# Opening of a one-core graph-network kernel: first loads in order of need on two queues, weights split straight from their raw copies, layers 2 and 3 split among the first stages

**Trace summary.** One profiled execution on the slowest core, in us unless ns is written; L12 is line 12 of the kernel. 1 busy time (PEld: TensorE's weight loads), 2 busy tenths in 40 slices (PEclk: granted clock), 3 DMA queues, 4 the chain that ended last, 5 costly groups with the idle time before them and its releaser, 6 DMA issues.

```text
span 2503.7 us, 48215 instructions
## 1 busy us (share of the span) xinstructions
PE 2399.7 (96%) x16007; PEld 1702.9 (68%) x16104; DVE 2022.2 (81%) x7199; ACT 2027.2 (81%) x4202; POOL 1681.0 (67%) x1610
## 2 busy tenths in 40 slices
PE   2699999999999999999999999999999999999995
PEld 2477767777677766777767776777767776677764
DVE  3777788878888788878887888887898878888867
ACT  2577788878887888888888888887888888888876
POOL 2355676667876678666776668666787667866674
PEclk8699999999999999999999999999999999999997
DMA  5111131213211222111321123211321122211121
GB/s 167 50 26 18 43 89 30 39 31 77 68 39 26 56 73 64 22 39 45 79 62 33 32 48 96 35 39 30 77 69 39 27 56 74 63 31 30 40 51 64
DMA packets 299274, 129.89 MB, mean 52 GB/s; under 512 B 210960, under 2 KB 297744, under 8 KB 299024
## 3 DMA queue, kind: packets, MB, share of 16 engines
q1 hardware_dynamic: 299024, 126.81, 21.3%
HBM read 59.66 MB, written 16.78 MB: 31 GB/s over the span
## 4 chain that ended last, share of the span: by engine, by line
PE 82%; DVE 6%; ACT 5%; POOL 4%; issue 2%; SPq 1%; DMA 1%; another core or an unknown queue 0%; DVEq 0%; POOLq 0%; ACTq 0%
PE psY L527 35%; PE psH L513 30%; PE psG L492 6%; PE psG L513 4%; PE psT L486 2%; PE psT L479 2%; PE psT L587 1%; PE psG L587 1%; ACT psH L693 1%; PE psH L463 1%; ACT rr L671 1%; ACT ghi L693 1%; ACT xs L671 1%; POOL rb L1214 1%; POOL xs L1191 1%
## 5 line engine op out<-in xcount | busy, mean ns | idle before, releaser
L527 PE MATMUL psY<-w2h,ghi 128*128 128x256 f16 x3072 | 837.4, 273 | 5.5 <-DVE rr L873 3.3
L527 PE MATMUL psY<-w2h,glo 128*128 128x256 f16 x3072 | 837.3, 273 | 0.0
L527 PE MATMUL psY<-w2l,ghi 128*128 128x256 f16 x3072 | 837.3, 273 | 0.0
L693 ACT ACTIVATE ghi<-psH,b1col 128x512 f16<-128x512 f32 x672 | 464.9, 692 | 308.3 <-PE psH L513 296.1
L863 DVE TENSOR_TENSOR glo<-psH,ghi 128x512 f16<-128x512 f32 x672 | 458.3, 683 | 253.2 <-ACT psH L693 252.9
L513 PE MATMUL psH<-hth,w1h 128*128 128x512 f16 x1344 | 509.8, 379 | 9.3 <-DMA htl<-nhl 5.8
L513 PE MATMUL psH<-htl,w1h 128*128 128x512 f16 x1344 | 509.9, 379 | 0.0
L513 PE MATMUL psH<-hth,w1l 128*128 128x512 f16 x1344 | 509.9, 379 | 0.0
L693 ACT ACTIVATE psH<-psH,b1col 128x512 f32<-128x512 f32 x672 | 446.4, 664 | 0.0
L527 PEld LDWEIGHTS psY<-w2h,ghi 128*128 128x128 f16 x3072 | 300.6, 98 | 101.2 <-DVE glo L863 7.3
L527 PEld LDWEIGHTS psY<-w2l,ghi 128*128 128x128 f16 x3072 | 300.6, 98 | 94.5
(11 more groups left out here) (176 smaller groups left out, 4708.3 us busy)
## 6 DMA issues: line engine op xcount, KB each, us to landing
xin<-in_x_dram SPq DMA_DIRECT2D x32, 512.0 KB, 3.8
x<-in_x_dram SPq DMA_DIRECT2D x32, 512.0 KB, 5.0
out_dram<-ob SPq DMA_DIRECT2D x30, 512.0 KB, 2.9
adjin<-in_adj_dram SPq DMA_DIRECT2D x33, 256.0 KB, 3.9
adj<-in_adj_dram SPq DMA_DIRECT2D x30, 256.0 KB, 3.3
glo<-in_L_gnn_W_dram SPq DMA_DIRECT2D x3, 1024.0 KB, 5.0
ghi<-in_L_gnn_W_dram SPq DMA_DIRECT2D x3, 1024.0 KB, 5.0
hth<-nhl SPq DMA_TRANSPOSE x96, 3.2
```

Source lines behind the costliest of these rows:

```text
L527: last = pe.matmul(psY[b // 2][:, b % 2 * D:(b % 2 + 1) * D], g[:, c, b * P:(b + 1) * P], w[:, l, c, :], start=(c == 0 and n == 0 and b % ...
L693: last = act.activation(dst, bank[:], ACT.Gelu, bias=b1col[:, layer(k), m:m + 1], scale=1.0 / WSCALE)
```

**Starting point.**

- median of 3 runs: 2504.99 us (2504.34 to 2505.41)
- the profiled execution: 2505.46 us, span 2503.7 us
- TensorE matmul busy over the span: 96%
- VectorE, ScalarE, GpSimd busy over the span: 81%, 81%, 67%
- 60 to 98 us: TensorE, VectorE, ScalarE busy, granted clock: 15.70, 28.03, 12.59 of 38 us, 0.50
- 130 to 160 us: TensorE, VectorE, ScalarE busy, granted clock: 29.95, 23.58, 24.12 of 30 us, 1.00
- issue of the transposes (hth) of stages 1 to 4: at 112.13, 134.06, 157.71 and 181.37 us
- one low part of a weight matrix (VectorE, L827): 2.29 us
- scaling of one W1 (ScalarE, L663): 2.19 us
- the product for the L1 scores (TensorE, L471): 3.42 us, at 33.48 us

**Computes.**

```python
def _L0_gnn_ref(x, adj, attn_w, attn_b, W1, b1, W2, b2, g1, beta1, g2, beta2):
    mask = adj.astype(jnp.float32) + jnp.eye(n, dtype=jnp.float32) > 0
    for l in range(3):
        si = x @ attn_w[l, :d]
        sj = x @ attn_w[l, d:]
        scores = si[:, :, None] + sj[:, None, :] + attn_b[l]
        scores = jnp.where(scores >= 0, scores, 0.2 * scores)
        scores = jnp.where(mask, scores, -jnp.inf)
        attn = jax.nn.softmax(scores, axis=-1)
        agg = jnp.einsum('bij,bjd->bid', attn, x)
        h = layernorm(x + agg, g1[l], beta1[l])
        ff = jax.nn.gelu(h @ W1[l] + b1[l], approximate=False) @ W2[l] + b2[l]
        x = layernorm(h + ff, g2[l], beta2[l])
    return x

h = jnp.maximum(_layernorm(x, axis=-1), 0.0)      # x: (128, 128, 256)
x = x + _L0_gnn_ref(h, adj, ...)
h = jnp.maximum(_layernorm(x, axis=-1), 0.0)
x = x + _L1_gnn_ref(h, adj, W, a1, a2)            # attention with W, a1, a2, then elu
return x
```

**Change tried.** The nodes of the first four groups and the edges of the first four are loaded into buffers of their own, in order on SyncE's queue; ScalarE's queue takes the attention row, the columns of g1 and beta1, W1 of layers 1 and 2, W2 of layer 1 and three broadcast rows. Each set has its own semaphore. The raw weights stay as loaded: ScalarE writes the scaled high part, and VectorE forms the low part as raw times scale minus high. Layer 1 is split in the windows -2, -1 and 0; W1 and W2 of layer 2 in the windows 1 and 2, of layer 3 in the windows 4 and 5. The products with beta1 go to the windows -3, -1 and 2, that for the L1 scores to window 3. `score_shift`, `fold_scores` and parts of the making of rows move to later windows too.

```diff
-    def prepared(it, k):
-        return [k - FIRST] if isinstance(it, int) and it == 0 and k < FIRST + L else []
+    def first(it, k):
+        return isinstance(it, int) and it == 0 and k < PER
+    def landed(it, s):
+        return 16 * (it * SLOTS + s + 1 - SLOTS)
...
-        stage_w = [g[:].rearrange("p a b -> p (a b)").bitcast(F32) for g in (ghi, glo)]
-        consts_in = sem("consts_in")
-        stage_in = [sem(f"stage_in{i}") for i in range(2)]
+        first_adj = [adjin[:], adj1[:], le1[:].bitcast(I32), lpts[:].bitcast(I32)]
+        raw1 = [[flat(wide(glo, 0)), flat(wide(glo, 1))], [flat(x1[0][:]), flat(x1[1][:])],
+                [flat(ob[0][:]), flat(ob[1][:])]]
+        raw2 = [[flat(wide(ghi, 0)), flat(wide(ghi, 1))], [flat(x1[2][:]), flat(x1[3][:])],
+                [flat(x1[0][:]), flat(x1[1][:])]]
+        w1_in = [sem(f"w1_in{l}") for l in range(L)]
+        w2_in = [sem(f"w2_in{l}") for l in range(L)]
+        first_in = [sem(f"first_in{i}") for i in range(SLOTS)]
+        edges_in = [sem(f"edges_in{i}") for i in range(SLOTS)]
+        attn_in = sem("attn_in")
+        cols_in = sem("cols_in")
+        bias_in = [sem(f"bias_in{l}") for l in range(L)]
+        rows_in = sem("rows_in")
+        more_in = sem("more_in")
+        l1_in = sem("l1_in")
+        rows_ok = sem("rows_ok")
+        abk_ok = sem("abk_ok")
+        g1s_ok = sem("g1s_ok")
...
-            def piece(n):
-                if n >= 2:
-                    sp.wait_ge(w_ok, n - 1)
-                src = (W2 if n % 2 == 0 else W1)[n // 2].rearrange("(k p) f -> p k f", p=P)
-                dst = stage_w[n % 2].rearrange("p (k f) -> p k f", k=src.shape[1])
-                sp.dma_start(dst, src).then_inc(stage_in[n % 2], 16)
...
+            def load_w1(l):
+                for c in range(KD):
+                    sp.dma_start(raw1[l][c], W1[l][c * P:(c + 1) * P, :]).then_inc(w1_in[l], 16)
+            def load_w2(l):
+                for c in range(2):
+                    part = W2[l][c * F // 2:(c + 1) * F // 2, :].rearrange("(k p) f -> p k f", p=P)
+                    sp.dma_start(raw2[l][c].rearrange("p (k f) -> p k f", f=D), part).then_inc(w2_in[l], 16)
+            def load_b1(l):
+                with nc.allow_non_contiguous_dma(reason="a small constant"):
+                    sp.dma_start(b1raw[:, l, :], b1[l].rearrange("(k p) -> p k", p=P)).then_inc(bias_in[l], 16)
...
-            load_nodes(0, 0)
-            load_edges(0, 0)
-            piece(1)
-            for src, dst in ((b1, b1raw), (g1, g1col), (beta1, be1col)):
-                for l in range(L):
-                    with nc.allow_non_contiguous_dma(reason="a small constant"):
-                        sp.dma_start(dst[:, l, :], src[l].rearrange("(k p) -> p k", p=P)).then_inc(consts_in, 16)
-            for dst, src in ((rows[:, :, 0], g1), (rows[:, :, 1], beta1), (b2row, b2), (rows[:, :, 2], g2),
-                             (rows[:, :, 3], beta2), (rows[:, :, 4:6].rearrange("p l a d -> p l (a d)"), attn_w)):
-                sp.dma_start(dst, src.rearrange("(a l) d -> a l d", a=1).broadcast_to((P, L, src.shape[1]))
-                             ).then_inc(consts_in, 16)
-            with nc.allow_non_contiguous_dma(reason="a small constant"):
-                sp.dma_start(abias[:].rearrange("p l a -> p (l a)"), attn_b.rearrange("(a l) -> a l", a=1)
-                             .broadcast_to((P, L))).then_inc(consts_in, 16)
-            sp.dma_start(l1w[:], L1_W.rearrange("(k p) f -> p k f", p=P)).then_inc(consts_in, 16)
-            with nc.allow_non_contiguous_dma(reason="a small constant"):
-                for i, a in enumerate((L1_a1, L1_a2)):
-                    sp.dma_start(l1a[:, :, i:i + 1], a.rearrange("(k p) o -> p k o", p=P)).then_inc(consts_in, 16)
-            piece(0)
+            for g in range(SLOTS):
+                sp.dma_start(xs[g][:], grp(x_dram, 0, g)).then_inc(first_in[g], 16)
+                if g < 2:
+                    sp.dma_start(first_adj[g], grp(adj_dram, 0, g)).then_inc(edges_in[g], 16)
+            load_b1(0)
+            sp.dma_start(first_adj[2], grp(adj_dram, 0, 2)).then_inc(edges_in[2], 16)
+            load_b1(1)
+            def late_loads():
+                for dst, src in ((rows[:, :, 2], g2), (rows[:, :, 3], beta2)):
+                    sp.dma_start(dst, src.rearrange("(a l) d -> a l d", a=1).broadcast_to((P, L, D))
+                                 ).then_inc(more_in, 16)
+                sp.dma_start(rows[:, 1:L, 4:6].rearrange("p l a d -> p l (a d)"),
+                             attn_w[1:L].rearrange("(a l) d -> a l d", a=1).broadcast_to((P, L - 1, 2 * D))
+                             ).then_inc(more_in, 16)
+                sp.dma_start(first_adj[3], grp(adj_dram, 0, 3)).then_inc(edges_in[3], 16)
+                load_w1(2)
+                load_w2(1)
+                load_b1(2)
+                sp.dma_start(l1w[:], L1_W.rearrange("(k p) f -> p k f", p=P)).then_inc(l1_in, 16)
+                with nc.allow_non_contiguous_dma(reason="a small constant"):
+                    for i, a in enumerate((L1_a1, L1_a2)):
+                        sp.dma_start(l1a[:, :, i:i + 1], a.rearrange("(k p) o -> p k o", p=P)).then_inc(l1_in, 16)
...
+                if first(it, k) and k == -1:
+                    late_loads()
+                if first(it, k) and k == 3:
+                    sp.wait_ge(w_ok, 8)
+                    sp.wait_ge(b1_ps, 2)
+                    apart(sp)
+                    load_w2(2)
...
             def hidden_bias(l):
 
-                pe.wait_ge(stage_in[1], 16 * (l + 1))
-                if l == 0:
-                    pe.wait_ge(consts_in, 16 * CONSTS)
-                w = stage_w[1].rearrange("p (k f) -> p k f", k=KD)
-                if l >= 1:
-                    pe.wait_ge(b1_ok, l)
+                pe.wait_ge(w1_in[l], 16 * KD)
+                pe.wait_ge(cols_in, 16 * 2 * L)
+                bank = psH[0] if l < 2 else psG[1]
                 for m in range(MF):
                     for c in range(KD):
-                        last = pe.matmul(psH[0][:, m:m + 1], w[:, c, m * P:(m + 1) * P],
+                        last = pe.matmul(bank[:, l * MF + m:l * MF + m + 1], raw1[l][c][:, m * P:(m + 1) * P],
                                          be1col[:, l, c:c + 1], start=(c == 0), stop=(c == KD - 1))
                 last.then_inc(b1_ps, 1)
...
-                    if isinstance(it, int) and it == 0 and k % SLOTS == 0:
-                        pe.wait_ge(w_ok, 2 * l + 2)
+                    if first(it, k) and k % SLOTS == 0:
+                        pe.wait_ge(w_ok, 4 * l + 2)
...
+                if c == 0 and first(it, k) and k % SLOTS == 0:
+                    pe.wait_ge(w_ok, 4 * l + 4)
...
-                if isinstance(it, int) and it == 0 and k == 0:
-                    pe.wait_ge(b1_ok, L)
+                if first(it, k) and k == 0:
+                    pe.wait_ge(b1_ok, 2)
+                if first(it, k) and k == 3:
+                    pe.wait_ge(b1_ok, 3)
+                if first(it, k) and k == 4:
                     pe.wait_ge(uu_ok, 1)
...
+                    if step == 2 and first(it, k) and k == -1:
+                        hidden_bias(1)
...
-                    hidden_bias(l)
-                    if l == 0:
-                        folded_scores()
+                if first(it, k) and k == -3:
+                    hidden_bias(0)
+                if first(it, k) and k == 2:
+                    hidden_bias(2)
+                if first(it, k) and k == 3:
+                    folded_scores()
...
-            def scale_piece(n):
-                l = n // 2
-                act.wait_ge(stage_in[n % 2], 16 * (l + 1))
-                if n % 2 == 1:
-                    if l == 0:
-                        act.wait_ge(made, 3)
-                    act.wait_ge(b1_ps, l + 1)
-                    for c in range(KD):
-                        w = stage_w[1][:, c * F:(c + 1) * F]
-                        last = act.activation(w, w, ACT.Copy, scale=g1s[:, l, c:c + 1])
-                else:
-                    last = act.activation(stage_w[0], stage_w[0], ACT.Copy, scale=WSCALE)
-                last.then_inc(scaled, 1)
+            def load_consts():
+                act.dma_start(rows[:, 0:1, 4:6].rearrange("p l a d -> p l (a d)"),
+                              attn_w[0:1].rearrange("(a l) d -> a l d", a=1).broadcast_to((P, 1, 2 * D))
+                              ).then_inc(attn_in, 16)
+                with nc.allow_non_contiguous_dma(reason="a small constant"):
+                    for src, dst in ((g1, g1col), (beta1, be1col)):
+                        for l in range(L):
+                            act.dma_start(dst[:, l, :], src[l].rearrange("(k p) -> p k", p=P)).then_inc(cols_in, 16)
+                for c in range(KD):
+                    act.dma_start(raw1[0][c], W1[0][c * P:(c + 1) * P, :]).then_inc(w1_in[0], 16)
```

(185 more changed lines are left out.)

**Effect.** Run time went down by 1.5%.

| | before | changed |
|---|---|---|
| median, range | 2505.19 us (2504.34 to 2505.41, 4 runs) | 2467.15 us (2466.35 to 2468.51, 4 runs) |
| ratio | | 0.9849 (95% interval 0.9832 to 0.9866) |
| profiled execution's span | 2503.7 us | 2465.8 us |
| stage 0 starts on TensorE | 97.44 us | 47.92 us |

The kernel became 38.0 us faster. The timeline of the changed kernel's opening has the same steps as the earlier trace rows; columns: start, duration, engine, line, operation, tiles.

A forecast was written before the change was run, and what follows sets the result against it. The prediction took TensorE to bound the kernel after the opening, and a chain of waits to hold the opening. 47 - 10 - 3 - 2 = 32 us gained, so 2505 - 32 = 2473 us, between 2461 and 2484.

The forecast's parts named there:

- Step 1: In the opening: without the chain of group 0 and layer 1, stage 0 starts near 50 instead of 97.4 us, 47 us gained.
- Step 2: In windows 2 and 3: third product with beta1 (7.0 us) and product for L1 scores (3.4 us) give back about 10 us.
- Step 3: Ahead of the first GELU: the low part of W2 of layer 1 gives back about 3 us.
- Step 4: In windows 1, 2, 4 and 5: splits of layers 2 and 3 mostly fit idle ScalarE and VectorE time; 2 us allowed.
- The way to the other side: Opening and stages 1 to 5: loads delay stage 0 to 80 us or later, splits stall; some 2511 us; slower: 0.02.

**Why the prediction was right.**

**The main cause.** The kernel gained 38.0 us (2505.19 to 2467.15) because its opening, in which TensorE has no feed-forward work, became 49.5 us shorter: stage 0, the first feed-forward part, started at 47.9 instead of 97.4 us. Two things did it, and each was shown by putting it back. With one shared wait for all first loads put back on VectorE, the kernel took 2484.05 us, 16.9 more. With the chain of load, product with beta1 and split put back for one layer after the other, it took 2490.78 us, 23.7 us more than the same kernel without the chain, which took 2467.13 us. Together they are 40.6, more than the 38.0 of the change, so they overlap by at least 2.6 us: with the chain back, ScalarE reached the norm of the first group only at 26.63 us, so that over half of the 22.3 us by which the changed kernel has this norm earlier was lost. The order of the loads is not the cause: the first nodes were issued first in the kernel before too and landed 3.8 us after their issue.

**What scaling in place and the separate copy to float16 cost** was not tried by itself. With the chain put back but without these two, the first product with beta1 started 11.0 us earlier than in the kernel before (15.64 against 26.66) and stage 0 14.1 us earlier (83.39 against 97.44). So some 3 us came up behind the first product. There the kernel before also had the product for the L1 scores and its copy in the chain (3.30 and 0.69 us), and the runs do not tell the two apart.

**What did not matter: where layers 2 and 3 are split.** With both made ready in the opening, but without the chain, the kernel took 2467.13 against 2467.15 us. Four low parts more ahead of the first GELU made stage 0 start 11.5 us and the transpose of stage 1 come 9.9 us later; the stages up to 5 then ran without the work that the change puts into them and gave 10.7 back. The prediction did not separate the two: it ascribed 47 us to the change's opening as a whole. That was right as a sum, and the deferral, which looks like the heart of the change, is neutral in it.

**Step 1, stage 0 near 50 us: right (47.9), with terms that missed both ways.** The landing of the first nodes, priced at 7 us, was at 6.95, but by luck: the 5.8 us after the issue were the median of three loads, the first of which had taken 3.8 us in the kernel before; in the changed kernel, where two queues issue at once, it took 6.1. From the statistics to the end of the norm 9.1 us and 2 of waiting for the columns were priced, and 9.95 were measured (6.95 to 16.90). GpSimd waited for the columns until 12.25 us, while the first statistics were done near 8.9; that is 3.4 us, not 2. In return one GpSimd operation on four columns, which took 3.07 us beside VectorE's low part in the kernel before, took 1.04. Earlier columns alone would have won almost nothing: ScalarE was issuing loads until 13.50 us and then loaded its table until 14.81, and the norm began at 14.83. Then 1.96 us went by until the scores (16.90 to 18.86), in which VectorE did the statistics of the next group, and no term was set for them. From the scores to the probabilities 11.4 us and 4 for splitting W1 were priced, and 12.9 measured (18.86 to 31.72), since most of the split fitted under the scores; the sums took 3.4 instead of 4 us, and from their statistics to stage 0 it was 12.8 instead of 12.7 (35.11 to 47.92).

**Step 2, about 10 us given back by two products: near in sum (9.1), wrong in make-up.** Here "given back" is what the changed kernel loses of its lead once stage 0 runs. The price of 7.0 us for the product of W1 of layer 3 with beta1 came from the opening, where each took 6.96 us. Among the full stages it took only 4.30 us on the chain of waits, and the product for the L1 scores, foreseen at 3.4, took 1.74. The rest was something else. First, within the block of 32 matmuls that are one column wide the granted clock fell from 1.00 to 0.50, that is, from 2.4 GHz to 1.2 GHz, and stayed there for some 6 us; the products behind the block took 2.4 us more. With the same product in three pieces between other matmuls the clock stayed at 1.00, the product itself took 3.25 us, and the kernel took 2463.87 us, 3.3 less. The Trainium skill, "TensorE: Matmul & The Clock Gate", section "What's actually happening", has the throttled state as the default that activity releases. The trace agrees for the start: the first product of all ran at the slow level (6.96 us against 3.25 in pieces at the full clock). Second, TensorE waits for VectorE to take each product's result, 0.33 us behind the one and 0.79 behind the other:

```profile
153.42 0.28 PE L558 MATMUL psY<-w2h,ghi 128*128 128x256 f16 x1 [0.79 <-DVE uu L1120]
```

4.30, 1.74, 2.4, 0.33 and 0.79 us make 9.6, near the 9.1 measured. With both products all but empty the kernel still took 2461.16 us, only 6.0 less, because TensorE then waited 1.13 and 1.04 us at these places. Two errors of the prediction, the slow-clock price and the missing aftermath, cancelled.

**Step 3, 3 us for the low part of W2 of layer 1 ahead of the first GELU: almost twice too large.** From the start of stage 0 to the transpose of stage 1 the changed kernel took 16.25 us and the kernel before 14.69, that is 1.6 more. With this low part done ahead of stage 0, in the kernel with all layers made ready in the opening, it was 14.71. The low part itself took 2.28 us on the chain (51.27 to 53.55), so some 0.7 of them cost nothing.

**Step 4, 2 us for the splits of layers 2 and 3: right in size (1.6), but not for the reason given, and it is one split of four.** The prediction let them fit into idle time of ScalarE and VectorE. The 1.6 us were lost in the window of stage 1, which has the split of W1 of layer 2; they were not lost when that split was done in the opening. What stood in the way there was GpSimd: its work for the scores of the later layers (`fold_scores`) ran beside VectorE's low parts, and each slowed the other:

```profile
92.92 2.36 POOL L1342 TENSOR_TENSOR xs<-rr,rows 128x1024 f32<-128x1024 f32 x1 [0.29 <-ACT rr L731]
95.24 3.48 POOL L1260 TENSOR_TENSOR rows<-rows 128x512 f32<-128x512 f32 x2
98.79 1.33 POOL L1265 TENSOR_TENSOR abk<-abk,shift 128x2 f32<-128x2 f32 x2
```

These are rows of the changed kernel's timeline; VectorE's two low parts beside them took 3.55 us from 96.24 us on, and its next scores waited for `abk` until 100.39. With that split done in the opening, and VectorE idle but for one operation of 0.68 us, the same GpSimd work took 2.49 and 0.47 us:

```profile
105.15 2.49 POOL L1252 TENSOR_TENSOR rows<-rows 128x512 f32<-128x512 f32 x2
107.72 0.47 POOL L1257 TENSOR_TENSOR abk<-abk,shift 128x2 f32<-128x2 f32 x2
```

and the low parts took 2.47 us. The split of W2 of layer 2 left no loss that can be seen: with the product beside it in three pieces, that stage was 2.7 us longer than 23.7, less than the product's own 3.25. The splits of layer 3 cost nothing: the stages there are 23.7 us apart in both kernels.

**TensorE was not full from stage 0 on,** as the prediction had it. The chain of waits runs through VectorE and ScalarE from 48 to 67 us and through VectorE, ScalarE and GpSimd from 81 to 107 us, and TensorE was busy 12.91 of 15 us between 55 and 70 us. The losses of steps 3 and 4 arose there.

**The way to the other side** was that many first loads share the DMA and hold ScalarE, with stage 0 at 80 us or later. ScalarE's issues did run until 13.5 us, and the DMA engines were busy until about 26 us, but the nodes of group 0 had landed by 6.95 us, because they were issued first. Its price of some 2511 us left out the 13 us that the prediction gives back for the products and the low part; with stage 0 at 80 us, 25 us of stalls and these 13, its terms come to about 2525 us. The range (2461 to 2484) held the time, which lies 5.9 us under the forecast of 2473: the opening gained 49.5 instead of 47 us, and 12.2 instead of 15 us were given back.

**What to carry to other kernels.**

Price an opening by the first group's own chain of work, step by step, and look for what stands between two steps that does not feed the next; here a shared wait (16.9 us) and a serial chain per layer (23.7 us) did. Once the chain is gone, moving the same work from the opening into full stages need not gain anything: ask what it costs in both places before rewriting for it. In this kernel a preparatory product of matmuls one column wide was 3.3 us cheaper spread between wide ones than in one block of 4.3 us.

**What the runs showed of the hardware.**

- **The clock fell within a block of one-column matmuls though TensorE counted as busy.** In the changed kernel, in a block of 32 of them (4.30 us), the granted clock fell from 1.00 to 0.50 between 122 and 123 us, with TensorE busy throughout from 118 to 124 us; in three pieces of 0.8 to 1.2 us between wide matmuls it stayed at 1.00. With all but four of them left out it stayed at 1.00 too, though TensorE then stood idle for 1.13 us.
- **The granted clock's column says 1.00 before its first change, whatever the engine runs at.** Between 30 and 36 us it reads 1.00 in the changed kernel, and eight float32 matmuls of 256 columns took 3.78 us there, while eight of the same shape at 1.00 in the full stages took 1.89. The same product with beta1 took 6.96 us at 15.66 us and 3.95 us at 36.63 us. The durations of known matmuls tell the level, the column alone does not.
- **VectorE with two tensor inputs and GpSimd slow each other.** GpSimd's two products took 3.48 us beside VectorE's low parts and 2.49 us with VectorE almost idle; VectorE's took 3.55 us instead of 2.47. The Trainium skill, "GPSIMD Engine Reference", section "Specifications", has GpSimd's SBUF interfaces shared with VectorE and in contention with VectorE's instructions that have two SBUF inputs. The trace agrees, and shows it from both sides.
